# Gated cross-attention block on 8 cores: the opening reordered, and some values' products taken two tiles at a time

## The chip, the cores and the metric

The kernel runs on all 8 cores of one Trainium2 chip. Each core takes 2 of the 16 batch elements and works on its own; nothing is exchanged between cores. The metric is the device time of the slowest core in microseconds, median of 3 runs: 400.68 us before the change (400.61 to 401.26).

## The reference, cut to what matters

```python
x = x + tanh(g_xattn) * xattn(layernorm(x), ctx)      # x: 16 x 256 x 128, ctx: 16 x 1601 x 128
x = x + tanh(g_ffn)   * moe(layernorm(x))
# xattn: 16 query heads, 4 key/value heads (4 query heads share one), head size 64
Q, K, V = q @ Wq, ctx @ Wk, ctx @ Wv ; Q, K = rope(Q), rope(K)
scores = Q K^T / 8 + rel_pos_bias[:, clip(|i - j|)]   # 256 x 1601 a head, mask applied
out = softmax(scores) V @ Wo
# moe: gate logits of 8 experts, top 2 of the softmax, renormalised;
# each expert is 128 -> 512 -> gelu -> 128 with biases, and all 8 are computed
```

## The kernel before, in words

A core handles 2 batch elements x 4 key/value heads = 8 units, `u` = 0 to 7. One unit is one key/value head with its 4 query heads: 1024 query columns against 1601 keys, cut into 13 key tiles, `t` = 0 to 12 (`KT` = 13, the last tile has 65 rows). Projections and scores are computed as two or three float16 products with high and low parts (`three`, lines 777 to 779; `scores`, lines 856 and 861); the values' product (`times_v`, line 881) is float32. Every engine has its own program with the order written out by hand, and the engines meet at semaphores only. An instruction that waits holds all later ones on its engine.

The opening, before unit 0:

- SyncE (SP) issues all transfers in one fixed order: mask, bias, context, key weights, tokens, rope tables, query weights, value weights; then the window of the position bias `WB` (1.5 MB, line 282), which waits until the bias has been written to DRAM, and behind it four mask rows into `K` (line 291). This program is not touched by the change.
- TensorE projects keys in 7 rounds and queries in 4 (`prep_round`, lines 777 to 779) into a ring of three PSUM banks `pa0`, `pa1`, `op`. VectorE multiplies each round's result with its rope table (line 1144), which frees the bank, and GpSimd adds the two halves (`rope_sum`, line 460). In between, VectorE normalises the tokens (line 1240), TensorE turns them (line 1009, bank `mp`), ScalarE takes the high part (line 690) and VectorE the low part (`turned_low`, line 1248). The high parts of the weights are taken by ScalarE (`weight_high`, line 543), the low parts by VectorE (`weight_low`, line 1122).
- Dummy products (`filler`, line 833) keep TensorE busy in known gaps: 7 behind key round 5, 3 behind round 6, 4 behind the queries. One such product shows as two records.
- GpSimd then takes the low parts of keys and queries: `key_low` (line 484, one of 1024 and one of 577 columns), `query_low` (line 491).
- The maxima of unit 0's scores, used as the softmax's shift: 32 chunks (`chunk`, TensorE line 827, banks `st0` to `st3`; VectorE lines 1176 and 1179, each group of four two of 320 columns with the bias, two of 480 without). Among them TensorE computes the values (`values`, six `three` products each), and ScalarE copies them out (line 587). Then the maxima are reduced (1186), turned (838), written as a row (1193) and sent by SP into `Q` (line 341). The first scores of unit 0 wait for that row.

In a unit's step `t`, TensorE computes the scores of tile `t + 1` into one of two pairs of `st` banks, with chunks of the next unit's maxima in steps 0 to 9 (`PA_STEPS`: 2 in each of steps 0 to 3, 4 in each of steps 4 to 9, none in 10 to 12), then `times_v` of tile `t - 1`. ScalarE takes the exponential into a ring of four `E` buffers (line 605), GpSimd adds the tiles up for the denominator (lines 472 and 477); in unit 7 VectorE adds five of them (lines 1316 and 1320). An `E` buffer is free when its `times_v` and its sum are done. In step 12 `times_v` of tile 11 comes ahead of the next unit's first scores, so tiles 10 and 11 already stand next to each other. Behind unit 7 come its denominator (line 897) and the experts.

Of the kernel before, what the change touches and what calls it, by code (L numbers as in the profile page):

```python
# [74 lines left out]

AHEAD = 3
# [9 lines left out]
V_AHEAD, V_FIRST = 2, 6  # L86
# [25 lines left out]
def last_step(u, t):  # L112
    return divmod(u * KT + t - 1, KT)
# [12 lines left out]
def flamingo_block(nc, x, ctxT, mask, g_x, g_f, wq, wk, wv, wo2, bias_f, bias_far, gateT, w1, b1T, w2, b2,  # L126
# [8 lines left out]
    with ctx:  # L135
# [404 lines left out]
        def _(act):  # L540
# [147 lines left out]
            weight_high(wq_hl[:, 0, 0], wq_f[:, 0], "wq0_in", "wq_hi")  # L688
            act.wait_ge(s["xt_ps"], 1)
            act.activation(xnT[:, 0, :], mp[:, :], ACT.Copy).then_inc(s["xt_hi"], 1)  # L690
            key_high(0, 0)
            keys_direct(0)
            weight_high(wv_hl[:, 0], wv_f, "wv_in", "wv_hi")
            key_high(0, 1)
            keys_direct(1)
            for j in range(G):
                queries_direct(j)
            query_high(0)
# [67 lines left out]
        def _(pe):  # L766
# [229 lines left out]
            for r in range(KROUNDS):  # L996
                prep_round(0, r, ring[r % 3])
                if r == 1:

                    pe.wait_ge(s["init_dve"], 1)  # L1000
                    pe.wait_ge(s["any_up"], 2)
                    take("mp", s["anyb_up"], 1)
                    pe.matmul(mp[:, 0:B], ones[0:B, :], anydiag[:, :], start=True, stop=True).then_inc(s["any_ps"], 1)
                if r == 3:
                    take("mp", s["xt_lo"], 1)
                    pe.wait_ge(s["xn_up"], 1)
                    pe.wait_ge(s["ident_in"], 16)
                    for j in range(TT):
                        last = pe.transpose(mp[:, j * 128:(j + 1) * 128], xn_first[:, j, :], ident[:, :])
                    last.then_inc(s["xt_ps"], 1)  # L1010
                if r == KROUNDS - 2:
                    filler("round 5", "st0")
# [8 lines left out]

            pe.wait_ge(s["wv_hi"], 1)
            pe.wait_ge(s["wv_lo"], 1)
            for v in range(V_AHEAD):
                values(0, v, ("mp", "op")[v % 2])
            pe.wait_ge(s["init_pool"], 2)
            pe.wait_ge(s["rope_mul"], ROUNDS)
            for i in range(PA):
                chunk(0, i)
                if i % 8 == 4 and V_AHEAD + i // 8 < V_FIRST:  # L1030
                    values(0, V_AHEAD + i // 8, ("mp", "op")[(V_AHEAD + i // 8) % 2])
                elif i % 2:
                    filler("chunk", "pa0")
# [6 lines left out]
            for u in range(UNITS):  # L1040
                following = u + 1 < UNITS
                for t in range(KT):

                    chunks = list(range(PA_FROM[t], PA_FROM[t + 1])) if following else []
                    if t == KT - 1:
                        times_v(u, t - 1)
# [21 lines left out]
                    if KT * u + t and t < KT - 1:  # L1068
                        times_v(*last_step(u, t))
# [43 lines left out]
        def _(dve):  # L1113
# [279 lines left out]
            for r in range(KROUNDS):  # L1393
                prep_round(0, r, ring[r % 3])
                if r == 0:
                    token_norm(0, TT, 1)
                    context_low(0, 1)
                if r == 1:
                    dve.wait_ge(s["any_ps"], 1)
                    dve.tensor_copy(anyb[:, :], mp[:, 0:B]).then_inc(s["anyb_up"], 1)  # L1400
                if r == 2:
                    weight_low(wq_hl[:, 1, 0], wq_f[:, 0], wq_hl[:, 0, 0], "wq_hi", "wq_lo")
                if r == 4:
                    turned_low(0, TT * 128, 1)

# [5 lines left out]
            weight_low(wv_hl[:, 1], wv_f, wv_hl[:, 0], "wv_hi", "wv_lo")  # L1411
            dve.tensor_scalar(rq[:, 1], rq_in, anyb[:, 1:2], None, ALU.mult).then_inc(s["rq_up"], 1)
            for i in range(PA):
                chunk(0, i)
            maxima(0)
# [8 lines left out]
            for u in range(UNITS):  # L1424
                following = u + 1 < UNITS
                for t in range(KT):
# [3 lines left out]
                    if t + 1 < NEAR:  # L1430
                        bias(u, t + 1)
                    before = last_step(u, t)
# [117 lines left out]
```

## Time and profile before

| | us |
|---|---|
| median of 3 runs, slowest core | 400.68 (400.61 to 401.26) |
| the profiled execution's own time | 402.79 |
| its span on the slowest core (core 0) | 401.0 |
| spans of all eight cores | 397.1 to 401.0 |
| PE busy | 372.9 (93%) |
| DVE busy | 298.8 (75%) |
| POOL busy | 282.8 (71%) |
| ACT busy | 199.4 (50%) |

The granted TensorE clock is 1.000 on every core. The span runs from the first to the last instruction of a core; the profiled execution's own time is 1.8 us above the longest span. Engines: PE is TensorE, DVE is VectorE, ACT is ScalarE, POOL is GpSimd, SP is SyncE's queue. A busy PE is not PE at its peak, since matmuls are pipelined and their ends are modelled. Core 0 is meant wherever no core is named.

### The profile page before, as it was taken

The numbers are of one execution on the slowest core, as the hardware profiler recorded it, in microseconds if no ns is written. First come the engines' busy times: TensorE is split into PE (matmuls) and PEld (weight loads), VectorE is DVE, ScalarE is ACT, GpSimd is POOL, SyncE is SP. The second block draws the span as 40 slices with busy tenths as digits, with TensorE's granted clock in tenths as the row PEclk, the third lists the DMA queues.
The fourth block names the chain that finished last, engine by engine and source line by source line (L and its number), as shares of the span: only waits on it lengthen the run. The fifth ranks groups of instructions, "written<-read, shape, count | busy, mean of one in ns | idle before, by whom it ended". The sixth has DMA issues, their size and how long they took to land.

```text
span 401.0 us, 6212 instructions; the slowest of 8 cores (397.1 to 401.0 us)
## 1 busy us (share of the span) xinstructions
PE 372.9 (93%) x2150; PEld 179.1 (45%) x2150; DVE 298.8 (75%) x723; ACT 199.4 (50%) x282; POOL 282.8 (71%) x142
## 2 busy tenths in 40 slices
PE   0489879999999999999999999999999999979997
PEld 0376643433344334444442333324233323579986
DVE  6798888869685969386959695873977426885895
ACT  4263334355433543365326444533574586979552
POOL 9066248987999898859787987999699889620000
PEclk9999999999999999999999999999999999999999
DMA  6766640704400370304004606310500101000000
GB/s 130 262 196 157 201 138 0 220 31 113 157 1 2 82 199 0 80 2 157 2 1 85 197 0 185 120 38 23 188 0 2 53 0 55 1 2 2 0 15 16
DMA packets 13527, 31.19 MB, mean 78 GB/s; under 512 B 2052, under 2 KB 3342, under 8 KB 13496
## 3 DMA queue, kind: packets, MB, share of 16 engines
q1 hardware_dynamic: 13496, 30.80, 26.9%
q8 instruction: 17, 0.28, 0.3%
q14 instruction: 14, 0.11, 0.1%
HBM read 22.72 MB, written 0.33 MB: 57 GB/s over the span
## 4 chain that ended last, share of the span: by engine, by line
PE 79%; DVE 15%; issue 3%; DMA 1%; ACT 1%; DVEq 0%; SPq 0%; ACTq 0%
PE op L881 25%; PE pa L827 12%; PE st L856 11%; PE st L861 10%; PE mp L777 3%; DVE pm L1179 2%; PE pa L971 2%; PE mp L897 2%; DVE junk L1176 2%; PE mp L779 2%; PE mp L778 2%; DVE st L1201 2%; PE mp L908 2%; PE st L777 1%; DVE arena L1144 1%
## 5 line engine op out<-in xcount | busy, mean ns | idle before, releaser
L477 POOL TENSOR_TENSOR esum<-esum,E 128x1024 f32<-128x1024 f32 (+1 forms) x83 | 197.5, 2379 | 18.4 <-ACT E L605 10.7
L605 ACT ACTIVATE E<-st 128x1024 f32<-128x1024 f32 (+1 forms) x104 | 106.2, 1023 | 144.1 <-PE st L861 71.0
L881 PE MATMUL op<-E,V 128*64 128x512 f32 (+1 forms) x416 | 110.5, 614 | 0.0
L827 PE MATMUL pa<-K,Q 65*128 65x320 f16 x224 | 74.3, 337 | 0.9 <-issue 0.4
L856 PE MATMUL st<-Q,K 66*128 66x512 f16 (+1 forms) x208 | 73.2, 381 | 1.9 <-DMA Q<-mT 1.2
L1176 DVE CUSTOM_DVE_ANT_0 junk<-pa,WB 128x320 f32<-128x320 f32 x112 | 50.8, 488 | 27.2 <-PE pa L827 25.6
L1179 DVE TENSOR_REDUCE pm<-pa 128x1 f32<-128x481 f32 x112 | 68.4, 650 | 3.3 <-PE pa L827 1.2
L861 PE MATMUL st<-Q,K 128*128 128x512 f16 (+1 forms) x208 | 67.2, 379 | 0.0
L1201 DVE SCALAR_TENSOR_TENSOR st<-WB,anyb,st 128x512 f32<-128x512 f32 (+1 forms) x48 | 48.0, 1016 | 17.5 <-PE st L856 15.1
L827 PEld LDWEIGHTS pa<-K,Q 65*128 65x128 f16 x224 | 21.7, 97 | 62.2 <-DVE pm L1176 33.0
L881 PEld LDWEIGHTS op<-E,V 128*64 128x64 f32 (+1 forms) x416 | 21.7, 135 | 34.8 <-issue 31.4
L472 POOL TENSOR_TENSOR esum<-E 128x1024 f32<-128x1024 f32 x8 | 18.9, 2360 | 18.0 <-ACT E L605 18.0
L856 PEld LDWEIGHTS st<-Q,K 66*128 66x128 f16 (+1 forms) x208 | 19.5, 99 | 25.0 <-ACT E L605 9.8
L676 ACT ACTIVATE arena<-st,b_sb 128x256 f32<-128x256 f32 x64 | 25.1, 477 | 11.0 <-PE st L779 10.9
L861 PEld LDWEIGHTS st<-Q,K 128*128 128x128 f16 (+1 forms) x208 | 20.0, 99 | 21.7 <-issue 4.9
L460 POOL TENSOR_TENSOR arena<-arena 128x256 f32<-128x256 f32 (+1 forms) x14 | 9.8, 727 | 13.0 <-DVE arena L1144 13.0
L971 PE MATMUL pa<-arena 128*128 128x128 f32 x144 | 17.6, 275 | 0.0
L777 PE MATMUL st<-xnT,arena 128*128 128x256 f16 x64 | 17.5, 273 | 0.0
L778 PE MATMUL st<-xnT,arena 128*128 128x256 f16 x64 | 17.4, 273 | 0.0
L779 PE MATMUL st<-xnT,arena 128*128 128x256 f16 x64 | 17.4, 273 | 0.0
L777 PE MATMUL pa<-arena 128*128 128x256 f16 (+1 forms) x14 | 4.1, 300 | 13.9 <-DVE arena L1122 13.1
L484 POOL TENSOR_TENSOR arena<-arena 128x1024 f16<-128x1024 f32 (+1 forms) x8 | 13.8, 1730 | 4.4 <-ACT arena L566 4.4
(182 smaller groups left out, 561.2 us busy)
## 6 DMA issues: line engine op xcount, KB each, us to landing
WB<-bias_rel SPq DMA_DIRECT2D x8, 1536.0 KB, 7.7
K<-arena SPq DMA_DIRECT2D x23, 200.1 KB, 3.6
Q<-arena SPq DMA_DIRECT2D x23, 128.0 KB, 2.3
stage<-in_w SPq DMA_DIRECT2D x4, 512.0 KB, 3.7
arena<-in_w SPq DMA_DIRECT2D x4, 512.0 KB, 6.9
arena<-in_ctxT SPq DMA_DIRECT2D x2, 512.0 KB, 5.4
arena<-in_rope_k SPq DMA_DIRECT2D x2, 512.0 KB, 13.1
stage<-in_wq SPq DMA_DIRECT2D x2, 512.0 KB, 10.6
```

The source lines that it names most:

```text
L477: pool.tensor_tensor(acc[0:r], acc[0:r], E[0:r, n % ERING, :], ALU.add).then_inc(s["sum_up"], 1)
L605: act.activation(E[0:r, n % ERING, :], stp[n % 2][0:r, :], ACT.Exp).then_inc(s["e_up"], 1)
L777: pe.matmul(o, ah, bh, start=True, stop=False)
L778: pe.matmul(o, al, bh, start=False, stop=False)
L827: pe.matmul(bank[bk][:, 0:n], Q1[0:MROW + 1, g, hq * 128:(hq + 1) * 128], K1[0:MROW + 1, g, k0:k0 + n], start=True, stop=True).then_inc(s[ ...
L856: last = pe.matmul(o, K1[0:XROW + 1, g, k], Q1[0:XROW + 1, g, cols], start=first, stop=not first)
L861: last = pe.matmul(o, K2[:, g, k], Q2[:, g, cols], start=first, stop=not first)
L881: last = pe.matmul(op[hf * D:hf * D + D, :], V[0:r, b, t, g * D:(g + 1) * D], E[0:r, n % ERING, hf * 512:hf * 512 + 512], start=(t == 0), ...
L971: last = pe.matmul(bank[bk][:, j * 128:(j + 1) * 128], hid[n % HBUF][:, t], W2[:, w], start=(c == 0), stop=(c == HC - 1))
L1176: dve.tensor_tensor_reduce(junk[:, i % 2, 0:n], src, WB[v % 2][:, j, a:a + n], 1.0, -3.0e38, ALU.add, ALU.max, pm[:, hq, c:c + 1]).then_in ...
L1179: dve.tensor_reduce(pm[:, hq, c:c + 1], src, AX.X, ALU.max).then_inc(s["pa_max"], 1)
L1201: dve.scalar_tensor_tensor(p3, WB[u % 2][:, j0:j0 + nj, t * 128:t * 128 + w], anyb[:, b:b + 1], p3, ALU.mult, ALU.add).then_inc(s["bias_do ...
```

## The change: what it does

1. **Opening.** On VectorE the turned tokens' low part is taken behind key round 3 instead of round 4, and the query weights' low part behind all 7 key rounds instead of behind round 2. On ScalarE the tokens' high part goes ahead of the query weights' high part. The tiny product with `anydiag` goes to bank `st3` instead of `mp`, so the turning of the tokens no longer waits for the copy `anyb`. The value weights' high part (ScalarE) moves behind the first direct copy of queries, their low part (VectorE) behind the maxima's chunk 1, and the second batch's scaled query table `rq[:, 1]` (VectorE, line 1412) out of the opening into unit 0, step 5. The first two `values` of TensorE no longer stand ahead of the chunks: all six stand behind chunks 4, 8, 12, 16, 20 and 26.
2. **Pairs.** `TOGETHER` names steps in which `times_v` takes two tiles: the step before takes none. Step 12 stands there for units 0, 2, 4, 5, 6, 7; step 10 for units 0, 5, 6, 7; steps 6 and 8 for unit 7.

```diff
--- before.py
+++ after.py
@@ -73,6 +73,15 @@
 FILLERS = {"round 5": 7, "round 6": 3, "queries": 4, "chunk": 1, "maxima": 3, "turned": 2, "values": 4}
 
 
+TOGETHER = {0: (10, 12), 2: (12,), 4: (12,), 5: (10, 12), 6: (10, 12), 7: (6, 8, 10, 12)}
+
+
+def value_tiles(u, t):
+
+    later = TOGETHER.get(u, ())
+    return () if t + 1 in later else (t - 2, t - 1) if t in later else (t - 1,)
+
+
 AHEAD = 3
 PREP = {(0, r - AHEAD + 1): (1, r) for r in range(AHEAD, ROUNDS)}
 for _q in range(2, PAIRS):
@@ -83,7 +92,8 @@
 _after = {qr: divmod(u * KT + t + 1, KT) for (u, t), qr in PREP.items()}
 HIGHS = {_after[q, r]: (q, h) for q in range(1, PAIRS) for h, r in enumerate((KHALVES[0][2] - 1, KROUNDS - 1, ROUNDS - 1))}
 LOWS = {divmod(u * KT + t + 1, KT): qh for (u, t), qh in HIGHS.items()}
-V_AHEAD, V_FIRST = 2, 6
+V_CHUNKS = (4, 8, 12, 16, 20, 26)
+V_FIRST = len(V_CHUNKS)
 V_STEPS = {(2, 9): 0, (2, 10): 1, (2, 12): 2, (3, 0): 3, (3, 1): 4, (3, 2): 5, (3, 12): 6}
 CTX_UNIT, FRONT_UNIT = 1, UNITS - 2
 NORM_STEP = 5
@@ -685,16 +695,17 @@
             act.preload_act_table_set("natural_log_exp_and_others")
             rstd_of(0, TT, 1)
             context_high(0, 1)
-            weight_high(wq_hl[:, 0, 0], wq_f[:, 0], "wq0_in", "wq_hi")
             act.wait_ge(s["xt_ps"], 1)
             act.activation(xnT[:, 0, :], mp[:, :], ACT.Copy).then_inc(s["xt_hi"], 1)
+            weight_high(wq_hl[:, 0, 0], wq_f[:, 0], "wq0_in", "wq_hi")
             key_high(0, 0)
             keys_direct(0)
-            weight_high(wv_hl[:, 0], wv_f, "wv_in", "wv_hi")
             key_high(0, 1)
             keys_direct(1)
             for j in range(G):
                 queries_direct(j)
+                if j == 0:
+                    weight_high(wv_hl[:, 0], wv_f, "wv_in", "wv_hi")
             query_high(0)
             for v in range(V_FIRST):
                 values_out(0, v, ("mp", "op")[v % 2])
@@ -999,8 +1010,7 @@
 
                     pe.wait_ge(s["init_dve"], 1)
                     pe.wait_ge(s["any_up"], 2)
-                    take("mp", s["anyb_up"], 1)
-                    pe.matmul(mp[:, 0:B], ones[0:B, :], anydiag[:, :], start=True, stop=True).then_inc(s["any_ps"], 1)
+                    pe.matmul(bank["st3"][:, 0:B], ones[0:B, :], anydiag[:, :], start=True, stop=True).then_inc(s["any_ps"], 1)
                 if r == 3:
                     take("mp", s["xt_lo"], 1)
                     pe.wait_ge(s["xn_up"], 1)
@@ -1018,17 +1028,16 @@
             for r in range(KROUNDS, ROUNDS):
                 prep_round(0, r, ring[r % 3])
             filler("queries", "st2")
-
-            pe.wait_ge(s["wv_hi"], 1)
-            pe.wait_ge(s["wv_lo"], 1)
-            for v in range(V_AHEAD):
-                values(0, v, ("mp", "op")[v % 2])
             pe.wait_ge(s["init_pool"], 2)
             pe.wait_ge(s["rope_mul"], ROUNDS)
             for i in range(PA):
                 chunk(0, i)
-                if i % 8 == 4 and V_AHEAD + i // 8 < V_FIRST:
-                    values(0, V_AHEAD + i // 8, ("mp", "op")[(V_AHEAD + i // 8) % 2])
+                if i in V_CHUNKS:
+                    v = V_CHUNKS.index(i)
+                    if v == 0:
+                        pe.wait_ge(s["wv_hi"], 1)
+                        pe.wait_ge(s["wv_lo"], 1)
+                    values(0, v, ("mp", "op")[v % 2])
                 elif i % 2:
                     filler("chunk", "pa0")
             filler("maxima", "pa0")
@@ -1043,7 +1052,8 @@
 
                     chunks = list(range(PA_FROM[t], PA_FROM[t + 1])) if following else []
                     if t == KT - 1:
-                        times_v(u, t - 1)
+                        for i in value_tiles(u, t):
+                            times_v(u, i)
                     if t + 1 < KT:
 
                         for hf in range(2):
@@ -1065,8 +1075,11 @@
                         out_proj(u - 1)
                     if t == 4 and u:
                         denominator(u - 1)
-                    if KT * u + t and t < KT - 1:
-                        times_v(*last_step(u, t))
+                    if t == 0 and u:
+                        times_v(u - 1, KT - 1)
+                    elif 0 < t < KT - 1:
+                        for i in value_tiles(u, t):
+                            times_v(u, i)
                     if t == 10 and following:
                         turn_maxima(u + 1)
                     if (u, t) in PREP and not at_once(u, t):
@@ -1397,21 +1410,20 @@
                     context_low(0, 1)
                 if r == 1:
                     dve.wait_ge(s["any_ps"], 1)
-                    dve.tensor_copy(anyb[:, :], mp[:, 0:B]).then_inc(s["anyb_up"], 1)
-                if r == 2:
-                    weight_low(wq_hl[:, 1, 0], wq_f[:, 0], wq_hl[:, 0, 0], "wq_hi", "wq_lo")
-                if r == 4:
+                    dve.tensor_copy(anyb[:, :], bank["st3"][:, 0:B]).then_inc(s["anyb_up"], 1)
+                if r == 3:
                     turned_low(0, TT * 128, 1)
+            weight_low(wq_hl[:, 1, 0], wq_f[:, 0], wq_hl[:, 0, 0], "wq_hi", "wq_lo")
 
             dve.wait_ge(s["rq_in"], 16)
             dve.wait_ge(s["anyb_up"], 1)
             dve.tensor_scalar(rq[:, 0], rq_in, anyb[:, 0:1], None, ALU.mult).then_inc(s["rq_up"], 1)
             for r in range(KROUNDS, ROUNDS):
                 prep_round(0, r, ring[r % 3])
-            weight_low(wv_hl[:, 1], wv_f, wv_hl[:, 0], "wv_hi", "wv_lo")
-            dve.tensor_scalar(rq[:, 1], rq_in, anyb[:, 1:2], None, ALU.mult).then_inc(s["rq_up"], 1)
             for i in range(PA):
                 chunk(0, i)
+                if i == 1:
+                    weight_low(wv_hl[:, 1], wv_f, wv_hl[:, 0], "wv_hi", "wv_lo")
             maxima(0)
             maxima_out(0)
             for r in range(AHEAD):
@@ -1429,6 +1441,8 @@
                             chunk(u + 1, i)
                     if t + 1 < NEAR:
                         bias(u, t + 1)
+                    if (u, t) == (0, 5):
+                        dve.tensor_scalar(rq[:, 1], rq_in, anyb[:, 1:2], None, ALU.mult).then_inc(s["rq_up"], 1)
                     before = last_step(u, t)
                     if before in PREP and not at_once(*before):
                         prep_round(*PREP[before], "mp")
```

## Rows read from the trace of the kernel before

**Rows 1.** The view of cores: span and mean granted clock of two cores

```profile
core 0: 401.0 us, clock 1.000
core 3: 400.5 us, clock 1.000
```

**Rows 2.** The page's chain of waits, by engine

```profile
PE 79%; DVE 15%; issue 3%; DMA 1%; ACT 1%; DVEq 0%; SPq 0%; ACTq 0%
```

**Rows 3.** Timeline of VectorE, opening: start, us, engine, line, operation, count, [idle before <-releaser]

```profile
22.15 1.22 DVE L1122 SCALAR_TENSOR_TENSOR arena<-stage,arena 128x1024 f16<-128x1024 f32 x1 [0.83 <-ACT arena L543]
...
28.10 1.28 DVE L1144 TENSOR_TENSOR arena<-pa,arena 128x512 f32<-128x512 f32 x2
29.30 0.76 DVE L1122 SCALAR_TENSOR_TENSOR arena<-esum,arena 128x256 f16<-128x256 f32 x1
29.98 0.95 DVE L1412 TENSOR_SCALAR arena<-rden,anyb 128x512 f32<-128x512 f32 x1
31.95 0.49 DVE L1176 CUSTOM_DVE_ANT_0 junk<-st,WB 128x320 f32<-128x320 f32 x1 [1.02 <-issue]
```

**Rows 4.** Timeline of TensorE, the fillers behind key round 5

```profile
22.59 1.72 PE L833 MATMUL st<-ones 128*128 128x128 f32 x14
```

**Rows 5.** Timeline of GpSimd, opening

```profile
27.66 1.42 POOL L460 TENSOR_TENSOR arena<-arena 128x256 f32<-128x256 f32 x2 [0.62 <-DVE arena L1144]
...
30.60 3.55 POOL L484 TENSOR_TENSOR arena<-arena 128x1024 f16<-128x1024 f32 x2
34.12 1.99 POOL L491 TENSOR_TENSOR arena<-arena 128x1024 f16<-128x1024 f32 x1
```

**Rows 6.** VectorE's groups, shapes apart: line, shapes, count | busy us, mean ns

```profile
L1122 DVE SCALAR_TENSOR_TENSOR arena<-stage,arena 128x1024 f16<-128x1024 f32 x1 | 1.2, 1224 | 0.8 <-ACT arena L543 0.8
...
L1122 DVE SCALAR_TENSOR_TENSOR arena<-esum,arena 128x512 f16<-128x512 f32 x1 | 0.7, 673 | 0.0
```

**Rows 7.** Timelines of VectorE and GpSimd late in unit 6

```profile
309.06 1.81 DVE L1268 TENSOR_TENSOR lg<-lg,r 128x16 f32<-128x16 f32 x1
...
308.50 2.34 POOL L477 TENSOR_TENSOR esum<-esum,E 128x1024 f32<-128x1024 f32 x1
```

**Rows 8.** Core 3: timelines of TensorE and VectorE, the first chunk of the maxima

```profile
30.92 0.30 PE L827 MATMUL st<-K,Q 65*128 65x320 f16 x1 [0.39 <-DMA K<-mask_bias]
...
31.40 0.49 DVE L1176 CUSTOM_DVE_ANT_0 junk<-st,WB 128x320 f32<-128x320 f32 x1 [1.58 <-PE st L827]
```

**Rows 9.** Timeline of TensorE, unit 0, steps 10 to 12

```profile
85.75 0.60 PE L861 MATMUL st<-Q,K 128*128 128x512 f16 x2
86.28 1.08 PE L881 MATMUL op<-E,V 128*64 128x512 f32 x4
87.29 0.27 PE L838 MATMUL mp<-ident,mred 128*8 128x128 f32 x1
...
88.36 1.94 PE L881 MATMUL op<-E,V 128*64 128x512 f32 x8
90.23 0.60 PE L861 MATMUL st<-Q,K 128*128 128x512 f16 x2
```

**Rows 10.** Timelines of TensorE and GpSimd, the end of unit 7

```profile
346.01 1.08 PE L897 MATMUL mp<-esum,ones 128*64 128x512 f32 x4
...
341.96 3.33 POOL L477 TENSOR_TENSOR esum<-esum,E 128x1024 f32<-128x1024 f32 x1
```

**Rows 11.** Timelines of VectorE, TensorE and GpSimd, unit 0, steps 5 and 6

```profile
69.97 0.22 DVE L1149 TENSOR_TENSOR arena<-mp,arena 128x65 f32<-128x65 f32 x1
...
72.61 0.49 DVE L1176 CUSTOM_DVE_ANT_0 junk<-pa,WB 128x320 f32<-128x320 f32 x1 [0.89 <-PE pa L827]
...
71.43 0.28 PE L777 MATMUL mp<-xnT,arena 128*128 128x256 f16 x1
...
67.74 2.36 POOL L477 TENSOR_TENSOR esum<-esum,E 128x1024 f32<-128x1024 f32 x1
...
70.24 2.36 POOL L477 TENSOR_TENSOR esum<-esum,E 128x1024 f32<-128x1024 f32 x1
```

## The prediction, made before the changed kernel was timed

> **What bounds the kernel now.** I read the view of cores first. Core 0 has a span of 401.0 us, core 3 one of 400.5, at the full clock both [rows 1]. The time is that of the slowest core, so a gain on core 0 counts only as far as no other core is then later; core 3 is 0.5 us behind it. The page's chain of waits is PE 79% and DVE 15% [rows 2]: from unit 0 on the chain is TensorE's own queue, and VectorE's share lies mostly in the opening and in the maxima's chunks there. So a microsecond taken from TensorE's queue in the units is worth a microsecond, and one in the opening is worth what it brings forward the first chunk of the maxima, or more exactly the last.
>
> The timelines of the opening come next. On core 0 VectorE stands 0.83 us for the query weights, ends its last rope product at 29.38 (28.10 + 1.28), does the value weights' low part (0.76) and the second query table (0.95) until 30.93, stands 1.02 while TensorE starts late because two values' products come first, and begins chunk 0 at 31.95 [rows 3]. From there it runs without a gap through all 32 chunks. So what has to be found is when chunk 2, the first behind the inserted instruction, can start: before, at 31.95 + 0.82 = 32.77 (a chunk with bias is 0.49 us and overlaps the next by 0.08).
>
> **The opening, on core 0.** The 0.83 us stand goes: VectorE has rounds 3 to 6 and the turned tokens to do meanwhile. The turning itself starts about 1.4 us earlier, since it no longer waits for `anyb`; that is off the path. The query weights' low part (1.22) then comes last, behind round 6. Round 6 sits behind 7 fillers, about 1.6 us of the group's 1.72 [rows 4]; by my count of the order its result is at VectorE at 23.95, and the low part starts about 24.2, where GpSimd is in its rope sums. It ends at 25.3 if it goes first and at 26.0 if a sum of 0.71 (half of 1.42, [rows 5]) goes first. The table `rq[:, 0]` follows, then four products of about 0.64. The last ends at 28.95 or 29.2 against 29.38, so 0.2 to 0.4 us are gained. I take 0.3.
>
> Removed from before chunk 0: 0.76 + 0.95 of VectorE and the 1.02 stand, 2.73 less overlap, 2.57 from 29.38 to 31.95 [rows 3]. What stays is the passage from the last product through a chunk's matmul, about 0.5. Chunk 0 is then at 29.1 + 0.5 = 29.6, 2.35 us sooner. Behind chunk 1, at 30.4, stands `weight_low` of the value weights, and here is the step on which the opening hangs. It has 256 columns. The same instruction takes 1.224 us for 1024 columns and 0.673 for 512 [rows 6], a slope of 0.275 per 256, so about 0.40 for 256; it took 0.76, with GpSimd busy on sums of 0.71 beside it [rows 3, 5]. A tiny subtraction of 16 columns took 1.81 us and ended at 310.87, 0.03 after a GpSimd sum ended at 310.84 [rows 7]. Both read as an instruction that waits for GpSimd's current one to end. At 30.4 GpSimd will be in `key_low`: four sums at 0.71 from about 27.3 end at 30.1, and the 1024 columns take about 2.2 of the two's 3.55 [rows 5], until 32.2 or 32.3. The low part then ends at 32.6, and chunk 2 starts there, 0.2 us before the old 32.77. Nearly all that the opening won is given back in one wait, in which 30 chunks and everything behind them are queued on VectorE.
>
> The bounds of that insertion: 0.40 with no wait, chunk 2 at 30.8, 1.97 us gained; or 0.40 plus a full `key_low`, 2.6. I take 2.2, by the tiny subtraction, which is the nearest row for a long partner. The values themselves (six groups among the chunks where there were four, 0.66 each by my count) fit: four chunks keep VectorE 1.95 us, and TensorE needs about 1.8 for four chunks, two fillers and a group. If that cover were short by 0.1, it would cost 0.5 over five groups.
>
> The Trainium skill says in SBUF — State Buffer, "Who interferes with whom", that a VectorE instruction with two SBUF inputs contends with a GpSimd instruction that reads SBUF and that the loser fully blocks. By this rule the low part waits out `key_low` and the chunks, which read one operand from PSUM, do not; the 0.76 row could else be read as a flat surcharge of 0.36, by which the opening would gain about 1.6. The trace agrees with the rule in the 1.81 us row.
>
> **The opening, on the other cores.** Core 3's chunk 0 was not held by computation: TensorE stood 0.39 us for the mask rows, which stand behind the bias window on SP's queue, and started at 30.92, VectorE at 31.40 [rows 8]. The transfers stay as they were, so this core gains nothing before chunk 0, and behind chunk 1, at 32.2, it has the inserted 0.40 plus a wait of 0 to 2.0 us (`key_low`'s second part or `query_low`, 1.99, [rows 5]). Chunk 2 is at 32.6 to 34.6 there, against the 32.77 that core 0 had before. Taking a wait of 0.7, it is at 33.3: later than core 0's new 32.6 and 0.5 later than the old slowest. How late the window lands differs from run to run, so I put the opening, for the slowest core, at 0.35 us lost (bounds: 0.2 gained, 1.8 lost).
>
> **The second query table in unit 0.** Its 0.33 us (0.95 less a wait of about 0.6, as above) falls in step 5 behind two chunks, at 69.97, where `L1149` now starts. GpSimd's sum ends at 70.10 and its next starts at 70.24 [rows 11]. The table gets in between, ends at 70.45 and delays VectorE by 0.5; VectorE stands 0.89 before 72.61, and TensorE wants the bank `mp` at 71.43 [rows 11], which by then is free by 0.35. Cost 0 with this cover. Bounds: 0 and 2.1 (below).
>
> **The pairs.** Step 12 changes nothing: tiles 10 and 11 already stand together, as the group of 8 at 88.36 [rows 9]. The units where something lies between them, 1 and 3, are not named. Six pairs are new: step 10 in units 0, 5, 6, 7 and steps 6 and 8 in unit 7. A single product of two halves lasts 1.01 to the next float16 matmul (86.28 to 87.29), a pair 1.87 (88.36 to 90.23): 2 x 1.01 - 1.87 = 0.15 saved. Each entry from float16 also costs 0.09: two score matmuls at a pitch of 0.22 from 85.75 end at 86.19, the product starts at 86.28 [rows 9]. One entry less makes 0.24 a pair. In units 0, 5 and 6 TensorE bounds these steps, and the `E` ring of four holds: scores of tile 11 come a product earlier, and the exponential that needs tile 8's buffer comes only behind the pair. 3 x 0.24 = 0.72. In unit 7, three pairs bring 0.72, but the denominator waits for GpSimd's sum of tile 10, which ended at 345.29 (341.96 + 3.33), while TensorE came at 346.01 [rows 10]. GpSimd is busy without a gap there, so only 0.72 less 0.1 for the passage, 0.63, can be used. Sum 1.35. Bounds: 0 (the switch cost not saved) and 1.44.
>
> **Sum.** The profiled execution: 402.79, its span 401.0, so 1.79 around it. New span: 401.0 + 0.35 - 1.35 = 400.0, its own time 401.8. The median shown is 400.68, 2.1 below the profiled one; I take the same difference from it: 400.68 - 1.0 = 399.7.
>
> **Rivals.**
> A. The low part does not wait for `key_low`. For it: the chunks' own instructions ran at 0.49 beside GpSimd [rows 3, 5]. Against: both waits above. Core 0 gains 1.97, but core 3 keeps its 31.40 [rows 8] and reaches chunk 2 at 32.6, 0.2 gained. So 400.68 - 1.35 - 0.2 = 399.1, and 397.4 where no core's window is late; I take 398.2.
> B. A core whose window lands late meets `query_low` at its start. Chunk 2 at 34.6, 1.8 lost: 400.68 + 1.8 - 1.35 = 401.1.
> C. The other side: the second query table misses its gap. Place: VectorE, unit 0, step 5. From a request later than 70.24, 0.27 after the row's 69.97, GpSimd's next sum goes first until 72.60 [rows 11], and the table ends at 72.95. The rope products behind it free `mp` only at 73.5, and TensorE stands 2.1 us from 71.43. With the rest as forecast: 399.7 + 2.1 = 401.8.
> D. The pairs save nothing because a sum or an exponential comes late in each of them. For it: GpSimd is busy without a gap in unit 7 [rows 10]. Against: its lead there is 0.72. Time 400.68 + 0.35 = 401.0.
>
> **How the numbers follow.** Forecast 0.45, A 0.17, B 0.20, C 0.10, D 0.08. About 0.2%, 0.8 us, is what a measurement can tell from no change: 399.88 to 401.48. The forecast's own range is 399.1 to 400.3, and two thirds of it lie below 399.88, 0.31; with A that is 0.48, and B with a smaller wait adds 0.03: faster 0.51. Slower is C and a tail of B, 0.13. The rest, 0.36, is the same. The range must hold B and most of A and C: 398.0 to 401.5.
>
> **What would show it.** Right: `L1122` with 256 columns over 1 us on VectorE behind the second chunk, ending with a GpSimd `L484` or `L491`; chunk 2 on core 0 near 32.6; groups of 8 at `L881` in step 10 lasting 1.87; the denominator of unit 7 waiting under 0.2 us for GpSimd; no stand of TensorE near 71.4. Wrong: that `L1122` at 0.4 (A), a stand of 2 us in unit 0 (C), exponentials or sums late behind a pair (D). The prediction as a whole is wrong if the slowest core's maxima end more than 1 us from where they did.

## The result, and the profile after

The change makes the kernel slower. Its median is 403.44 us over 19 executions, against 400.73 us over 19 of the kernel before; the ratio is 1.0047, 95% interval 1.0034 to 1.006. Two of the 19 (430.95 and 456.99 us), in which the cores of one die had a mean clock of 0.904 or less, are left out of the ratio and of every count below. Forecast was 399.7 us with a range of 398.0 to 401.5.

The profiled execution took 401.95 us, less than its kernel's median, while the one of before (402.79) took more than its own. So the two traces are compared piece by piece, and the total only by the ratio. First the view of cores of the kernel after: span and mean granted clock of four cores.

```profile
core 0: 397.8 us, clock 0.995
core 1: 399.4 us, clock 0.996
...
core 3: 397.8 us, clock 1.000
...
core 7: 400.1 us, clock 0.991
```

Before, every core stood at 1.000 [rows 1]. Now seven of eight are below it, and the slowest core is the one furthest below. Two-microsecond slices of core 7 after, in the opening (columns: the slice, its length, busy us and instructions of PE, PEld, DVE, ACT and POOL, then PEclk, DMA share, GB/s):

```profile
26.00:28.00 2.00, 1.52 (x14) 1.28 (x12) 1.42 (x3) 1.41 (x4) 2.00 (x4) 1.00 0.56 162
28.00:30.00 2.00, 0.61 (x5) 0.57 (x6) 0.13 (x1) 1.48 (x3) 2.00 (x2) 1.00 0.08 32
30.00:32.00 2.00, 0.82 (x6) 0.41 (x3) 2.00 (x6) 0.00 (x0) 2.00 (x3) 0.88 0.51 118
32.00:34.00 2.00, 1.95 (x10) 1.52 (x11) 1.51 (x5) 0.47 (x1) 1.81 (x1) 0.50 0.97 261
34.00:36.00 2.00, 2.00 (x9) 1.38 (x8) 1.80 (x5) 0.12 (x1) 0.00 (x0) 0.50 1.04 213
36.00:38.00 2.00, 2.00 (x10) 1.44 (x9) 0.90 (x4) 0.60 (x1) 0.00 (x0) 0.50 1.10 215
38.00:40.00 2.00, 2.00 (x16) 1.69 (x15) 1.79 (x5) 0.48 (x1) 0.00 (x0) 0.91 1.15 166
```

PEclk falls to 0.50, which is 1.2 GHz in place of 2.4, and comes back at about 38.2. Ahead of the fall TensorE was busy 0.61 and 0.82 us of two slices. What it did there, in TensorE's timeline of core 7 after:

```profile
26.46 1.06 PE L844 MATMUL st<-ones 128*128 128x128 f32 x8
29.39 0.43 PE L838 MATMUL st<-K,Q 65*128 65x320 f16 x2 [1.88 <-DMA K<-mask_bias]
...
30.52 0.30 PE L838 MATMUL st<-K,Q 65*128 65x320 f16 x1
32.05 0.37 PE L788 MATMUL mp<-arena 128*128 128x256 f16 x1 [1.23 <-issue]
32.22 0.42 PE L789 MATMUL mp<-arena 128*128 128x256 f16 x1
...
33.98 1.01 PE L838 MATMUL st<-K,Q 65*128 65x481 f16 x2
```

A stand is a stretch in which an engine waits, in square brackets with its length. There are two here. The first, 1.88 us ahead of chunk 0, waits for the late mask rows; the first two values used to lie in it. The second, 1.23 us behind chunk 4, is the new wait for the value weights' low part (read off the order: the profile names only "issue"). From 32.2 the same matmul takes 0.42 us that took 0.27. The two need not come together. On cores 0, 2 and 5 TensorE had the second stand alone, 1.87 or 1.88 us, and on core 6 the first alone, 2.09 us; these four fell too, for a shorter time (mean clock 0.995 or 0.996). VectorE on core 7, in the same stretch:

```profile
29.87 0.49 DVE L1189 CUSTOM_DVE_ANT_0 junk<-st,WB 128x320 f32<-128x320 f32 x1 [2.45 <-PE st L838]
...
30.70 1.25 DVE L1135 SCALAR_TENSOR_TENSOR arena<-esum,arena 128x256 f16<-128x256 f32 x1
31.88 1.21 DVE L1192 TENSOR_REDUCE pm<-st 128x1 f32<-128x481 f32 x2
...
33.98 0.49 DVE L1189 CUSTOM_DVE_ANT_0 junk<-st,WB 128x320 f32<-128x320 f32 x1 [0.49 <-PE st L838]
...
37.45 0.49 DVE L1189 CUSTOM_DVE_ANT_0 junk<-st,WB 128x320 f32<-128x320 f32 x1 [1.05 <-PE st L838]
...
49.31 0.19 DVE L1199 TENSOR_REDUCE mred<-pm 128x8 f32<-128x32 f32 x1
```

Chunk 2 starts at 31.88 and the maxima are reduced at 49.31, 17.43 us later. VectorE, which used to run without a gap here [rows 3], now waits for TensorE. Core 3 after kept its clock:

```profile
31.14 0.97 DVE L1135 SCALAR_TENSOR_TENSOR arena<-esum,arena 128x256 f16<-128x256 f32 x1
32.02 1.21 DVE L1192 TENSOR_REDUCE pm<-st 128x1 f32<-128x481 f32 x2
...
46.94 0.19 DVE L1199 TENSOR_REDUCE mred<-pm 128x8 f32<-128x32 f32 x1
```

It takes 14.92 us for the same 30 chunks, as core 0 of before did (32.77 to 47.69), though TensorE had both stands there too, 0.94 and 0.95 us. So the lower clock costs core 7 2.5 us, on the stretch that everything waits for. Cores 0, 1, 2, 4 and 5 lose 1.1 to 1.3 us by the same subtraction, core 6 loses 0.4. The chain of waits now runs through the late mask rows: it has DMA 5%, where [rows 2] have 1%.

The Trainium skill describes the mechanism in "TensorE: Matmul & The Clock Gate", section "HAM oscillation — how this bites in real kernels": waits between bursts of matmuls make the gate halve the clock again, and the next burst starts slow. The slices of core 7 agree: PEclk goes from 1.00 to 0.50 across waits of 1.88 and 1.23 us.

### The profile page after: what moved, and what is told of

It is laid out like the page before. It is cut to its first block, busy times and chain, and to the rows that moved or that the text cites. A ratio compares the mean times of both kernels' runs of the same rounds, so it can differ in the third digit from the quotient of the medians.

```text
span 400.1 us, 6212 instructions; the slowest of 8 cores (397.3 to 400.1 us)
## 1 busy us (share of the span) xinstructions
PE 373.2 (93%) x2150; PEld 182.3 (46%) x2150; DVE 297.7 (74%) x723; ACT 198.9 (50%) x282; POOL 283.3 (71%) x142
## 4 chain that ended last, share of the span: by engine, by line
PE 73%; DVE 11%; DMA 5%; issue 4%; POOL 3%; ACT 2%; SPq 0%; DVEq 0%; ACTq 0%; POOLq 0%
PE op L892 22%; PE pa L838 12%; PE st L872 10%; PE st L867 10%; PE mp L788 3%; PE pa L982 2%; DMA mask_bias<-E 2%; POOL esum L487 2%; PE mp L908 2%; DMA K<-mask_bias 2%; PE mp L790 2%; PE mp L789 2%; DVE pm L1192 2%; DVE junk L1189 1%; PE mp L919 1%
## 5 line engine op out<-in xcount | busy, mean ns | idle before, releaser
L892 PE MATMUL op<-E,V 128*64 128x512 f32 (+1 forms) x416 | 109.2, 613 | 0.0
L788 PE MATMUL mp<-arena 128*128 128x256 f16 (+2 forms) x56 | 14.9, 272 | 2.7 <-issue 1.2
L982 PEld LDWEIGHTS pa<-arena 128*128 128x128 f32 x144 | 16.8, 192 | 0.1
```

Of the source, the lines that this page charges most:

```text
L788: pe.matmul(o, ah, bh, start=True, stop=False)
L892: last = pe.matmul(op[hf * D:hf * D + D, :], V[0:r, b, t, g * D:(g + 1) * D], E[0:r, n % ERING, hf * 512:hf * 512 + 512], start=(t == 0), ...
L982: last = pe.matmul(bank[bk][:, j * 128:(j + 1) * 128], hid[n % HBUF][:, t], W2[:, w], start=(c == 0), stop=(c == HC - 1))
```

## The experiments

Each was timed in five rounds beside the kernel before. The third column counts each core of each execution ("core executions") that kept a mean granted clock of 0.999 or more, and the fourth is the mean span of those alone. The slowest of eight cores sets the time, so a fall on one core in eight is enough to spoil it. The chips differ, so a mean is to be read against the bracketed one of the kernel before on the same chip. Where many cores fall, this mean stands for a part of them only: in the profiles of e3 and e5 the fallen cores are those whose mask rows came latest, and they are left out of it.

| kernel | ratio (95%) | at full clock | mean span of these, us |
|---|---|---|---|
| after | 1.0047 (1.0034 to 1.006) | 28 of 136 | 396.9 |
| e1_pairs | 0.997 (0.9938 to 1.0001) | 67 of 72 | 397.0 (398.3) |
| e2_opening | 1.0072 (1.0043 to 1.0102) | 16 of 80 | 398.8 (398.3) |
| e3_fill_values | 1.0057 (1.0036 to 1.0079) | 38 of 72 | 397.1 (398.3) |
| e4_fill_both | 0.9999 (0.9975 to 1.0023) | 68 of 72 | 398.5 (398.3) |
| e5_low_early | 1.0008 (0.9981 to 1.0035) | 64 of 88 | 395.9 (397.8) |
| e6_values_ahead | 0.9955 (0.9935 to 0.9975) | 88 of 88 | 396.8 (397.8) |
| e7_values_only | 1.0078 (1.0052 to 1.0103) | 21 of 88 | 397.7 (397.8) |
| e8_before_bare | 0.9995 (0.9971 to 1.0018) | 76 of 88 | 397.5 (397.8) |
| e9_low_early_fill | 0.9979 (0.9955 to 1.0003) | 81 of 96 | 396.7 (398.4) |
| e10_table_back | 0.9973 (0.9947 to 1.0) | 89 of 96 | 397.3 (398.4) |
| e11_more_pairs | 1.0043 (1.0018 to 1.0067) | 82 of 88 | 399.8 (398.4) |
| e12_rest_of_opening | 0.9986 (0.9963 to 1.0009) | 79 of 80 | 398.4 (398.4) |

The kernel before kept the full clock in 247 of 256 core executions beside e1 to e4, 259 of 264 beside e5 to e8, 222 of 232 beside e9 to e11 and 97 of 104 beside e12.

**The theory and its rivals.** Theory: the stands of TensorE that moving the values opened halve its clock in the opening. First rival: the loss is VectorE's new wait for GpSimd and the late window; the clock is a symptom and costs nothing. Second rival: the pairs share the loss.

**Which part.** e1 is the kernel before with the pairs:

```diff
+TOGETHER = {0: (10, 12), 2: (12,), 4: (12,), 5: (10, 12), 6: (10, 12), 7: (6, 8, 10, 12)}
...
+                    if t == 0 and u:
+                        times_v(u - 1, KT - 1)
+                    elif 0 < t < KT - 1:
+                        for i in value_tiles(u, t):
+                            times_v(u, i)
```

> Pairs alone, the opening as before. The theory (the changed kernel lost its time because TensorE's clock fell to the lower level in the opening) says that the pairs are innocent: all granted clocks at 1.000, the maxima ended where they did before, and 1.2 to 1.4 us less from the written row of maxima to the end: ratio 0.9965 to 0.997, some 399.3 us. The rival that the pairs cost time (a sum or exponential late behind each) gives a ratio of 1.000 or more.

e2 is the kernel after with `TOGETHER = {}`:

> The opening's edits alone, with the steps' values' products as before. The theory: the whole loss sits here. Granted clock 0.987 to 0.996 on most cores, maxima ended up to 2 or 4 us later than before on the worst, and from there to the end as before: ratio of the changed kernel plus the pairs' 1.35 us, 1.0047 + 0.0034 = 1.008, some 404 us. The rival that both parts share the loss gives a ratio between 1.000 and 1.005.

Both came out as the theory has them, but for one point: in e1's profiled execution cores 3 and 4 stood at 0.996. On both that fall was at 20 to 24 us, among the key rounds, where nothing was changed. The pairs gain 0.3% (the interval just reaches 1) and the opening loses 0.7%; the second rival falls.

e7 narrows the opening to one edit, made to the kernel before:

```diff
-V_AHEAD, V_FIRST = 2, 6
+V_CHUNKS = (4, 8, 12, 16, 20, 26)
...
-            for v in range(V_AHEAD):
-                values(0, v, ("mp", "op")[v % 2])
...
+                if i == 1:
+                    weight_low(wv_hl[:, 1], wv_f, wv_hl[:, 0], "wv_hi", "wv_lo")
```

> The kernel before with one part of the change alone: the values' products behind chunks 4, 8, 12, 16, 20 and 26, none ahead of chunk 0, and the low part of their weights behind chunk 1. No pairs, no other reordering. Clock theory: this alone brings the fall of the clock, full clock in under 0.5 of the core executions, and a ratio of 1.005 to 1.009, as the whole opening had (1.0072). Rival (it takes the reordered query weights as well): full clock above 0.8, ratio under 1.003.

Full clock in 24% of the core executions and a ratio of 1.0078: this edit alone is the whole loss. Its worst core in the profile, core 2, in slices:

```profile
28.00:30.00 2.00, 0.85 (x6) 0.53 (x5) 0.00 (x0) 1.36 (x2) 2.00 (x2) 1.00 0.07 18
30.00:32.00 2.00, 0.45 (x1) 0.10 (x1) 1.02 (x5) 0.00 (x0) 2.00 (x3) 0.58 0.51 118
32.00:34.00 2.00, 0.00 (x0) 0.00 (x0) 2.00 (x2) 0.00 (x0) 1.66 (x1) 0.50 0.93 245
34.00:36.00 2.00, 1.96 (x10) 1.53 (x11) 1.51 (x5) 0.48 (x1) 0.00 (x0) 0.50 1.00 219
```

On this core the low part met `query_low` at its start, which is case B's meeting: VectorE took 2.13 us for it from 31.81, and TensorE stood 2.68 and 2.06 us around it. The maxima were reduced at 51.42.

Core 4 of the same execution kept its clock at 1.000 (TensorE's timeline):

```profile
31.06 0.27 PE L778 MATMUL mp<-arena 128*128 128x256 f16 x1 [1.97 <-issue]
```

TensorE stood 1.97 us for the low part here, and the 30 chunks still took 14.92 us (30.88 to 45.80). So such a stand costs the stretch nothing by itself; the lost time comes with the lower clock.

**Stand or clock.** e3 and e4 fill the stands with dummies and leave VectorE's and GpSimd's work as it is in the kernel after:

```diff
-FILLERS = {... "queries": 4, ...}
+FILLERS = {... "queries": 4, "values 0": 7, ...}       # e3
+FILLERS = {... "queries": 12, "values 0": 7, ...}      # e4
...
+                        filler("values 0", "pa0")      # e3 and e4
                         pe.wait_ge(s["wv_hi"], 1)
```

> The changed kernel with 7 dummy products (1.72 us) on TensorE behind chunk 4, ahead of its wait for the value weights' low part, where it stood 1.2 to 1.9 us. VectorE, GpSimd and the low part's wait are as in the changed kernel. Clock theory: the cores that had this stand alone (0, 2, 4, 5) keep 1.000 and end the maxima some 1 us sooner; the cores that also stood 1.9 us ahead of chunk 0 for the late mask rows (1, 6, 7) may still fall. Time 0.5 to 1.5 us under the changed kernel's 1.0047, so a ratio of 1.001 to 1.003. Rival (the loss is VectorE's wait for GpSimd and the late window, and the clock only a symptom of it): dummies change nothing, ratio 1.0047.

> The same, and 8 dummies more behind the queries (12 in place of 4, 2.1 us more), ahead of chunk 0. Clock theory: no core falls below 1.000; the last step before the maxima's end is then 14.9 us behind chunk 2 as before the change, so near 46.9 to 47.3 on the slowest core, and with the pairs' 1.35 us the time is 398.7 to 399.7, a ratio of 0.995 to 0.9975. Cores whose mask rows were there early lose up to 1.5 us ahead of chunk 0, much of which the low part's wait for GpSimd gives back. Rival (no clock effect): ratio 1.0047 or up to 1 us worse than that for the delayed chunk 0.

e3 raised the full-clock share from 21% to 53%, and yet its ratio did not fall (e1 and e2, on e3's chip, multiply to 1.0042 for the kernel after). Core 5 of e3 shows why: the mask rows were later than any number of dummies behind chunk 4 could help, and the dummies then ran at the low clock, in the path (TensorE's timeline).

```profile
31.67 0.69 PE L838 MATMUL st<-K,Q 65*128 65x320 f16 x2 [3.86 <-DMA K<-mask_bias]
...
34.08 3.19 PE L844 MATMUL pa<-ones 128*128 128x128 f32 x14
37.07 0.42 PE L788 MATMUL mp<-arena 128*128 128x256 f16 x1
```

Seven dummies took 3.0 us where [rows 4] have 1.72 for seven. Chunks of that core ended at 51.86. The time I had expected for e3 (1.001 to 1.003) was wrong because it counted the cores that are cured, and not the one that sets the time.

e4 restores the clock (94%), and that takes back 0.58% against e3, on the same chip. The first rival said that no dummy can change the time; in that form it falls, and whether VectorE's wait costs something beside the clock is left to e5. But e4 does not come to the 0.995 to 0.9975 that I expected. Eight dummies are 2.1 us on TensorE, and on the cores whose mask rows were in time they delay chunk 0: in the profiles it comes at 29.2 to 29.6 us on cores 0, 2 and 4 of e4, and at 27.6 to 28.1 on cores 1, 2 and 6 of e3. For the mean core dummies cost nearly what the clock had cost (398.6 us over all core executions of e4, 398.9 in e3); it is the slowest core that gains by them.

**Is VectorE's wait for GpSimd a part of it?** e5 takes the low part ahead of chunk 0 and leaves the values among the chunks:

```diff
+            weight_low(wv_hl[:, 1], wv_f, wv_hl[:, 0], "wv_hi", "wv_lo")
             for i in range(PA):
                 chunk(0, i)
-                if i == 1:
-                    weight_low(wv_hl[:, 1], wv_f, wv_hl[:, 0], "wv_hi", "wv_lo")
```

> The changed kernel with the value weights' low part back ahead of chunk 0 on VectorE, where GpSimd is in its short rope sums: it should take 0.76 us in place of 0.9 to 1.9, and TensorE's second stand (1.2 to 1.9 us behind chunk 4) should be gone, while the values' products stay among the chunks and the first stand, ahead of chunk 0, stays (0.5 us more of it, since chunk 0 waits for the low part on VectorE only). Clock theory: timely cores keep 1.000, cores with late mask rows (a stand over 2 us ahead of chunk 0) still fall: share of core executions at the full clock from 0.21 to about 0.5, slowest core little better, ratio 1.002 to 1.005. Rival (the wait for GpSimd in VectorE's queue is the loss): it is gone, ratio 0.996 to 0.998.

The low part takes 0.62 us there and the second stand is gone. At full clock its cores take 395.9, the least of the table, but the late ones are missing from this mean; over all core executions it is 396.8, 1.0 us under the kernel before. And 27% of the core executions still fall, by the first stand alone. Core 4 of e5, TensorE's slices and its one long wait:

```profile
28.00:30.00 2.00, 0.00 (x0) 0.00 (x0) 0.00 (x0) 1.36 (x2) 2.00 (x2) 0.86 0.40 133
30.00:32.00 2.00, 1.96 (x8) 1.50 (x9) 1.32 (x5) 0.00 (x0) 2.00 (x3) 0.50 0.48 112
...
30.04 0.69 PE L838 MATMUL st<-K,Q 65*128 65x320 f16 x2 [2.65 <-DMA K<-mask_bias]
```

The ratio of 1.0008 lies between the theory's band (1.002 to 1.005) and the rival's (0.996 to 0.998): both have a share. By the two ratios, taken on different chips, putting the low part early is worth about 0.4% against the kernel after. Core 2, whose mask rows were in time in the four profiles compared here, separates the shares. From its last rope product's end to the reduced maxima it takes 19.4 us in the kernel after, 18.1 in e3, where dummies kept the clock, and 16.3 in e5; the kernel before takes 18.3. So on this core the clock costs 1.3 us and the low part's late place 1.8. With the clock kept the kernel after is no slower here than before: VectorE's wait gives back what the opening had won, and the clock makes the loss.

e9 is e5 with nine dummies (`"queries": 9`) behind the queries in place of four:

> The changed kernel with the low part ahead of chunk 0 (as in the run with it early) and 9 dummies behind the queries in place of 4 (1.3 us more), so that only the stand ahead of chunk 0 is shortened, by work without any use. Clock theory: full clock in over 0.95 of the core executions where it was 0.73, timely cores up to 1 us later than in that run, the slowest core 1 to 2 us sooner: ratio 0.995 to 0.998. Rival (the late landing of the mask rows is the cost, whatever TensorE does meanwhile): ratio as in that run, 1.0008.

Full clock went from 73% to 84%, less than the 95% expected, and the ratio to 0.9979. The intervals of e5 and e9 overlap and the chips differ, so the step is in the expected direction and no more.

e8 opens a stand in the kernel before, with no values moved (`"queries": 4` becomes 0):

> The kernel before with the 4 dummies behind the queries (1.06 us) left out; they compute nothing that is used. TensorE then stands 1.8 us in place of 0.8 ahead of the first two values, behind which 1.3 us of values come. Clock theory: a stand alone is not enough when work follows without a second one; a part of the core executions falls, mostly those with late mask rows, full clock between 0.5 and 0.9 of them, ratio 1.000 to 1.005. Rival (dummies have no bearing on the time): ratio 1.000, clocks as before.

The stand ahead of the values grew to 1.68 us, and the full clock share fell from 98% to 86%, as expected. The time did not move (0.9995), which is what the rival had. Each fall was to 0.996 or more: the twelve fallen core executions have a mean span of 398.9 us and the others 397.5, so a fall goes with a longer span here too, but the ratio shows none of it within its interval (0.9971 to 1.0018). The length of a stand alone does not tell which core falls: single ones of 1.87 and 1.88 us went with a fall in the kernel after, and core 4 of e7 kept the clock through one of 1.97. What else decides was not measured.

**The repair.** e6 is the kernel after with two values and their low part ahead of chunk 0 again:

```diff
-V_CHUNKS = (4, 8, 12, 16, 20, 26)
+V_AHEAD, V_CHUNKS = 2, (4, 12, 20, 28)
...
+            pe.wait_ge(s["wv_hi"], 1)
+            pe.wait_ge(s["wv_lo"], 1)
+            for v in range(V_AHEAD):
+                values(0, v, ("mp", "op")[v % 2])
...
+            weight_low(wv_hl[:, 1], wv_f, wv_hl[:, 0], "wv_hi", "wv_lo")
             for i in range(PA):
```

> The changed kernel with the values as before: two products and the low part ahead of chunk 0, four among the chunks. Kept are the reordered query weights, turned tokens and anydiag's bank, the second query table in unit 0, and the pairs. Clock theory: TensorE's stand ahead of chunk 0 is 1.3 us shorter, nearly all cores at 1.000 (0.93 or more of the core executions, as with the pairs alone), ratio 0.995 to 0.9975: at least the pairs' gain, and up to 0.3 us more from the last rope product. Rival (the reordered weights or the table in unit 0 cost something too): over 0.998.

All 88 core executions keep the full clock, and 0.9955 (0.9935 to 0.9975) beats the kernel before and, by the ratios, the kernel after. Core 3 of e6, whose mask rows were late too:

```profile
28.44 0.27 PE L787 MATMUL mp<-arena 128*128 128x256 f16 x1 [0.54 <-issue]
...
30.32 0.43 PE L837 MATMUL st<-K,Q 65*128 65x320 f16 x2 [0.41 <-DMA K<-mask_bias]
```

The two values lie in the wait for the mask rows and leave two stands of 0.54 and 0.41 us. e12 is e6 with `TOGETHER = {}`, e10 is e6 with `rq[:, 1]` back in the opening:

> The version with the values' two products ahead of chunk 0, without the pairs: what is left of the change is the order of the weights' and tokens' parts, anydiag's bank and the second query table in unit 0. If the two parts of the change simply add, the ratio is 0.9955 + 0.0034 = 0.999, with full clock in at least 0.95 of the core executions. If the pairs were all of that version's gain and the rest of the opening is worth nothing, 1.000; if the rest costs something, over 1.001.

> The version with the values' two products ahead of chunk 0 and the pairs, and the second query table put back into the opening, where it stood before. If its place in unit 0 is free, as the forecast had it, and its place in the opening too (VectorE stands 1.9 us there for TensorE), the ratio is the same 0.9955 within 0.001. If the table in the opening held VectorE's chunk 0, it is 0.001 to 0.002 higher.

e12's 0.9986 times the pairs' 0.997 is 0.9956, which is e6, so the numbers fit parts that add. Whether the rest of the opening is worth anything by itself is open, since e12's interval holds 1. e10's 0.9973 lies in the band that I had given for a table that holds chunk 0. But e10 ran on another chip than e6 and their intervals overlap, and the traces say otherwise: from the last rope product's end to chunk 0, a core with timely mask rows takes 2.42 us in e10 (core 1, 27.44 to 29.86) and in e6 (core 1, 27.02 to 29.44). So the table in the opening does not hold chunk 0, and its place costs nothing that shows. What e10 adds is a limit of the repair: on cores 0 and 5 of its profile the mask rows were so late that TensorE stood 1.53 and 1.08 us ahead of chunk 0 all the same, and both fell to 0.995. Full clock was kept in 93% there and in e11, and by the kernel before in 96% on that chip.

**How far the pairs go.** e11 adds eight pairs to e6: steps 6 and 8 in units 0, 5 and 6, step 10 in units 2 and 4.

> The version with the values' two products ahead of chunk 0, and eight more pairs: steps 6 and 8 in units 0, 5 and 6, step 10 in units 2 and 4. If each pair is worth 0.24 us as the forecast has it, 1.9 us less: ratio 0.9955 - 0.0048 = 0.991. Rival: in steps 6 and 8 of units with chunks the scores come a product earlier and wait for the exponential or for a maximum's bank, or the pair waits for an exponential; the pairs there save nothing or cost up to 1 us each: ratio 0.995 to 1.01.

By the ratios it lost 0.9% against e6, some 3.5 us on different chips, and 0.7%, or 2.8 us, against e10, which has the pairs of e6 and ran on the same chip as e11. It is the rival's sign, with a wait mostly at another place than it named. TensorE's timeline of core 0 of e11, unit 0:

```profile
69.40 0.28 PE L787 MATMUL mp<-xnT,arena 128*128 128x256 f16 x1 [0.55 <-DVE arena L1172]
...
71.92 1.94 PE L891 MATMUL op<-E,V 128*64 128x512 f32 x8
...
77.08 0.28 PE L787 MATMUL mp<-xnT,arena 128*128 128x256 f16 x1 [0.76 <-DVE arena L1172]
```

A step without its `times_v` has nothing to do while VectorE empties bank `mp` of the last projection round: TensorE stands 0.55 to 0.76 us, three times, and 0.40 us twice for the maxima's bank, at 261 and 267 us. That is 2.9 us of new waits. From the first turning of the maxima to the last, core 0 of e11 takes 263.1 us where core 0 of e6 takes 260.5, so 2.6 more in place of 1.9 less. The new waits are 2.9 of these 4.5 us; the other 1.6 I have not placed.

## Why the prediction was wrong, point by point

**The step that failed** is the cost put on TensorE for the values that were moved: "The values themselves ... fit", with 0.5 us if that cover were short. It sized TensorE's work in matmuls at the full clock and gave no price to what TensorE did *before* them. Removing two values ahead of chunk 0 left a stand of up to 2.1 us (cores 1 and 6), and the low part's wait, which the forecast had put on VectorE at 2.2 us, was passed on to TensorE as a second stand of up to 1.9 us. With them the clock halved, which cost core 7 2.5 us of the chunks. Neither was in the sum, no rival had the clock, and the range had no room for it. The closing line, "wrong if the slowest core's maxima end more than 1 us from where they did", is what happened: 49.31 against 47.69, +1.6 in the profiled executions.

**The opening without the clock** went better than forecast. On core 0 chunk 0 came at 28.31 (29.6 forecast) and chunk 2 at 30.95 (32.6), because its last rope product ended at 27.73 and not at 29.1. That is no gain of the reordering: core 0 was the late one in the old profile, whose cores differed by 2.7 us there, and the mean over eight cores is the same before and after within 0.1 us. So the 0.3 us put on the reordered weights doesn't show. The passage from the product to chunk 0 was 0.58 (0.5 forecast). On the slowest cores chunk 2 came at 31.88 and 32.44, so the opening would have ended at 47.4 at the latest (32.44 + 14.92): 0.3 us gained where the sum had 0.35 lost. It lost 2.9 (e2's 0.0072 times 401.7) by the runs.

**The value weights' low part** did wait for GpSimd: it took 0.89 to 1.90 us on the eight cores, never the 0.4 of case A. GpSimd's timeline on core 7:

```profile
28.32 3.35 POOL L494 TENSOR_TENSOR arena<-arena 128x1024 f16<-128x1024 f32 x2
```

These two end at 31.67, and the low part ends at 31.95, 0.28 later. On the other seven cores it ends 0.28 or 0.29 behind the first or the second of the two. The mechanism and the sign stated for it were right; 2.2 was taken, and 1.9 was the most in this profile (2.13 in e7's).

The Trainium skill's rule in "SBUF — State Buffer", "Who interferes with whom", that a VectorE instruction with two SBUF inputs contends with a GpSimd one that reads SBUF, and that the one that comes second is blocked until the first is done, holds in these rows: VectorE's instruction came second and ended 0.28 us behind.

**The transfers** did bind the other cores, as forecast: core 7's TensorE waited 1.88 us for the mask rows. Case B's meeting with `query_low` did not occur in the profile of after (it did in e7's).

**The second query table** cost nothing. VectorE on core 7, and the next projection round on TensorE:

```profile
70.26 0.48 DVE L1445 TENSOR_SCALAR arena<-rden,anyb 128x512 f32<-128x512 f32 x1
...
71.72 0.28 PE L788 MATMUL mp<-xnT,arena 128*128 128x256 f16 x1
```

It met the gap between two sums on all eight cores (0.480 to 0.483 us each), and TensorE did not stand. GpSimd's sum on core 7 had ended at 70.38 (68.03 + 2.35) and the next began at 70.52, so the gap was there as forecast. Case C did not occur.

**The pairs** gained what was forecast. TensorE of core 7, steps 10 and 12 of unit 0, and the end of unit 7:

```profile
85.46 1.94 PE L892 MATMUL op<-E,V 128*64 128x512 f32 x8
87.33 0.27 PE L849 MATMUL mp<-ident,mred 128*8 128x128 f32 x1
...
345.17 1.94 PE L908 MATMUL mp<-esum,ones 128*64 128x512 f32 x8
```

The new pair lasts 1.87. From the first turning of the maxima to the last, units 0 to 6, it is 260.4 to 261.0 us after, 260.5 on core 7, against 261.2 to 262.6 before: 0.7 by the cores of before that did not wait for their row of maxima (core 0 of before did, 1.25 us), 0.72 forecast. From that last turning to the end of the span it is 90.0 for 90.45, so 0.45 where 0.63 was forecast; the denominator came 0.1 us behind GpSimd's sum, as stated. Together 1.2 of 1.35, and e1 measured 0.997, which is 1.2 us, with an interval of 0.9938 to 1.0001. Case D falls.

So one cost that was not seen, some 3 us on the slowest core, turned a gain of 1 us into a loss of 1.9.

## What to carry to other kernels

A block of TensorE's work in front of a late transfer is not only work to be brought forward: it can be what keeps the clock at 2.4 GHz through the wait, as here. When such a block is moved, add up the stands that it leaves and the matmuls between them, and price the stretch behind at 1.2 GHz before the chance of "fits" is given. Fill such a wait with work that has to be done anyway (e6; a wait that is longer still gets through, as in e10), since dummies long enough for the latest core delay all the others (e4), and dummies that come behind the fall run at the low clock themselves (e3). And where several cores decide by their slowest, count how often any of them falls, not what the typical one gains: e5 and e6 have the same mean span over all their core executions, 396.8 us on the same chip, and ratios of 1.0008 and 0.9955.

## What the runs showed of the hardware that I had not expected

- The low clock outlasts its cause. On core 7 the stands ended at 32.05, and the clock stayed at 0.50 until about 38.2 with TensorE busy all the while.
- A core's mean granted clock goes with its span. In the kernel after, 28 core executions at 0.999 or more have a mean span of 396.9 us, 65 at 0.995 to 0.998 one of 398.1, 37 at 0.990 to 0.994 one of 400.4, and 6 below that one of 401.7. All but one of the 17 executions have a core of the last two kinds. Not all of the difference is the clock's: in the profile cores 1 and 7, which fell, also began chunk 0 later (30.66 and 29.87 us) than cores 0 and 2 (28.31 and 27.61).
- `rq[:, 1]`'s instruction takes 0.95 us in the opening [rows 3], on all cores and in e10 as well, and 0.48 in unit 0. GpSimd is busy in both places. What makes the difference was not tried.
